# The edge pass of a graph network: running counts by group in one bank, ranks in one run, scatters by pair of tiles

**Profiler page.** How to read it: one execution, slowest core, us unless ns; L and a number is a source line. 1 busy time by engine, 2 the same in 40 slices (tenths; PEclk the granted TensorE clock), 3 DMA queues, 4 the chain that set the end, 5 groups by cost and what they waited for, 6 DMA issues and landing times. The chain is left out here.

```text
span 12484.4 us, 143001 instructions
## 1 busy us (share of the span) xinstructions
PE 7052.7 (56%) x29033; PEld 4880.8 (39%) x29033; DVE 6560.5 (53%) x9541; ACT 2694.2 (22%) x5148; POOL 8088.7 (65%) x8098
## 2 busy tenths in 40 slices
PE   6677777777777775015555635333334533333398
PEld 5344444444444443015554213333333333333243
DVE  7788888888888886659997011111111111111212
ACT  0355555555555553101110001000000100000000
POOL 0677777777777775577777645777775577777500
PEclk9988888888888887556666866555555655555599
DMA  1566655555555558326666823111112311111176
GB/s 21 126 154 154 155 154 154 153 153 153 153 154 155 154 154 114 17 83 195 195 195 226 338 115 104 26 26 26 26 26 51 114 26 26 26 26 26 37 257 237
DMA packets 1025690, 1463.71 MB, mean 117 GB/s; under 512 B 514414, under 2 KB 728366, under 8 KB 1006625
## 3 DMA queue, kind: packets, MB, share of 16 engines
q1 hardware_dynamic: 633922, 1075.86, 28.5%
q0 software_dynamic: 284800, 382.51, 13.2%
q10 hardware_dynamic: 106848, 4.01, 1.0%
HBM read 947.67 MB, written 513.96 MB: 117 GB/s over the span
## 5 line engine op out<-in xcount | busy, mean ns | idle before, releaser
L1572 POOL DMA_INDIRECT l2s_got<-rel_d,all_grel x3232 | 3049.2, 943 | 1398.9 <-issue 863.0
L1589 PE MATMUL l2s_ps<-l2s_got,l2s_oh 128*128 128x65 f32 (+1 forms) x6464 | 1469.9, 420 | 2550.8 <-DMA l2s_got<-rel_d,all_grel 2550.8
L1589 PEld LDWEIGHTS l2s_ps<-l2s_got,l2s_oh 128*128 128x128 f32 x6464 | 1406.0, 330 | 2615.5 <-issue 2615.5
L882 PE MATMUL edge_z<-edge_w,edge_feats 128*128 128x512 f32 x3232 | 1996.8, 703 | 597.1 <-PEq L879 597.1
L1610 DVE TENSOR_TENSOR l2s_oh<-l2s_iota,all_dloc 128x1024 f32<-128x1024 f32 x404 | 494.7, 1225 | 3500.2 <-DVEq L1615 3499.8
L802 POOL DMA_INDIRECT rows_d<-edge_rows,edge_place x1624 | 1714.0, 1055 | 698.8 <-issue 494.7
L1286 POOL DMA_INDIRECT count_d<-counts_aval,counts_aidx x1568 | 1668.5, 1064 | 752.8 <-issue 528.8
L794 POOL DMA_INDIRECT edge_gath<-h_d,edge_idx x1624 | 1615.7, 995 | 494.9 <-issue 494.9
L1379 PE MATMUL at_ps<-at_msg,at_oh 128*128 128x128 f32 x3520 | 738.5, 395 | 698.6 <-PEq L1375 698.6
L885 PE MATMUL edge_z<-edge_products,edge_oh_dstT 128*128 x3232 | 1101.8, 427 | 0.0
L885 PEld LDWEIGHTS edge_z<-edge_products,edge_oh_dstT 128*128 128x128 f32 x3232 | 702.8, 217 | 944.5 <-issue 944.5
(11 more groups left out here) (396 smaller groups left out, 8343.5 us busy)
## 6 DMA issues: line engine op xcount, KB each, us to landing
at_rows<-rows_d SPq DMA_DIRECT2D x444, 528.0 KB
count_d<-edge_zero SPq DMA_DIRECT2D x202, 994.0 KB
l1s_cnt<-count_d SPq DMA_DIRECT2D x49, 3136.0 KB, 16.3
ch_cnt<-count_d SPq DMA_DIRECT2D x49, 1600.0 KB, 6.4
rel_d<-l2t_out SPq DMA_DIRECT2D x100, 768.0 KB, 3.3
ch_cnt<-count_d SPq DMA_DIRECT2D x49, 1536.0 KB, 6.1
edge_drow<-loc_d SPq DMA_DIRECT2D x203, 256.0 KB
edge_lrow<-low_d SPq DMA_DIRECT2D x203, 256.0 KB
```

What stands on the lines that cost most here:

```text
L882: pe.matmul(z[p % 2][:, t, :], feats[q][:, j * P:(j + 1) * P], w[:, :], start=True, stop=False, skip_group_check=True)
L1572: pool.indirect_dma_start(out=got[k % RING][:, j, 0:cols], out_offset=None, in_=table, in_offset=bass.IndirectOffsetOnAxis(ap=index[:, w:w ...
L1589: ins = pe.matmul(ps_flat[:, bass.ds(blocks[j], wide)], oh[q][:, j, :], got[r][:, j, 0:wide], start=False, stop=True, skip_group_check=True)
```

**Starting point.**

| | before |
|---|---|
| time, median of 3 | 12488.8 us (12484.84 to 12488.93) |
| profiled execution | 12487.1 us, span in the trace 12484.4 us |
| VectorE (DVE) busy, whole span | 6560.5 us (53%) |
| TensorE matmuls (PE) busy, whole span | 7052.7 us (56%) |
| GpSimd (POOL) busy, whole span | 8088.7 us (65%) |
| ScalarE (ACT) busy, whole span | 2694.2 us (22%) |
| gathers of the edge pass (L794) | x1624, mean 995 ns |
| scatters of the edge pass (L802) | x1624, mean 1055 ns |

**Task.**

```python
i, j = (edge_index[0], edge_index[1])            # src, dst
x_i = x[i]
x_j = x[j]
out_i = act(jnp.concatenate([x_i, edge_attr], -1) @ W).reshape(-1, HEADS, DIM)
out_j = act(jnp.concatenate([x_j, edge_attr], -1) @ W).reshape(-1, HEADS, DIM)
alpha = act((jnp.concatenate([out_i, out_j], -1) * att).sum(-1))
...                                              # batch norm of alpha over the edges, act
alpha = segment_softmax(alpha, i, N_NODES)
msg = out_j * alpha[:, :, None]
aggr = jax.ops.segment_sum(msg, i, num_segments=N_NODES)
out = aggr.mean(1) + bias
```

**Modification.**

- Running counts of a whole group are formed in one PSUM bank with nine slots: one fp32 matmul with the identity puts the carried counts into all of them, and each of eight matmuls adds a tile's counts to every later slot. One copy by ScalarE of 9x50 values takes the place of eight copies of 49.
- The places of a group's eight tiles are formed in one run on TensorE, right after the first pair's `outs`; the next group's counts come after the last pair. The transposes of the next group's gathered rows are moved ahead of the last pair.
- On VectorE the places are picked in the first pair, and the logits are added up and released pair by pair (four additions in the place of one).
- GpSimd gathers for the group after the next, eight in a row, and then scatters the current group's rows, two tiles at a time as a pair is released.
- The zeros for the count table are written in pieces of half the length, twice as many, from half the buffer.

In this diff the semaphores' declarations are left out.

```diff
--- before.py
+++ after.py
@@ -705,7 +705,7 @@
     soft = [e.sb(f"soft{p}", [P, 2, WIDE]) for p in TWO]
     prod = e.sb("prod", [P, 2, WIDE])
     dots = e.sb("dots", [P, G, 2 * HEADS])
-    upto = [e.sb(f"upto{q}", [P, NB]) for q in TWO]
+    upto = e.sb("upto", [P, G + 1, NB])
     same = e.sb("same", [P, G, P], BF16)
     earlier = [e.sb(f"earlier{q}", [P, G, P], BF16) for q in TWO]
     pick = e.sb("pick", [P, G, NB])
@@ -716,32 +716,33 @@
     z = [e.ps(f"z{p}", [P, 2, WIDE]) for p in TWO]
     at = e.ps("at", [P, 512])
     at_hi = at[:, 0:G * NB].rearrange("p (g b) -> p g b", b=NB)
-    nxt = e.ps("nxt", [P, 512])
+    counted = e.ps("counted", [P, 512])
+    runs = counted[:, 0:(G + 1) * NB].rearrange("p (g b) -> p g b", b=NB)
     att_ps = e.ps("att_ps", [P, 2, OUTJ])
-    ZERO = -(-NU * LD // (P * 8 * GROUPS))
+    ZERO = -(-NU * LD // (P * 16 * GROUPS))
     zero = e.sb("zero", [P, ZERO])
-    count_parts = net.count_d[0:8 * GROUPS * P * ZERO].rearrange("(n p k c) -> n p k c", p=P, k=4, c=ZERO)
-    assert 8 * GROUPS * P * ZERO <= NU * LD + EP
+    count_parts = net.count_d[0:16 * GROUPS * P * ZERO].rearrange("(n p k c) -> n p k c", p=P, k=8, c=ZERO)
+    assert 16 * GROUPS * P * ZERO <= NU * LD + EP
     zero_made, cleared = net.sem("edge_zero_made"), net.sem("edge_cleared")
     edge_tiles = a["edge_t"].rearrange("d (n e) -> d n e", e=P)
...
     with nc.Block() as block:
@@ -778,40 +779,41 @@
                 for q in TWO:
                     load_group((it * 2 + q + 1) * G, 1 - q)
                     sp.dma_start(count_parts[bass.ds(it * 2 + q, 1), :, :, :].rearrange("n p k c -> (n p) k c"),
-                                 zero[:, None, :].to_broadcast([P, 4, ZERO])).then_inc(cleared, 16)
+                                 zero[:, None, :].to_broadcast([P, 8, ZERO])).then_inc(cleared, 16)
             sp.wait_ge(cleared, 16 * 2 * GROUPS)
         @block.gpsimd
         def _(pool):
-            pool.iota(place[1][:, :].bitcast(I32), [[P, G]], base=EP, channel_multiplier=1).then_inc(spare_made, 1)
-            pool.wait_ge(rows_ready, 1)
-            pool.wait_ge(spare_made, 1)
-            pool.dma_start(net.spare_d[0], rows[1][:, 0, 0:1]).then_inc(scattered[0], 16)
-            def gather(q):
-                pool.wait_ge(idx_ready, 1).then_inc(idx_ready, -1)
-                for j in range(G):
+            pool.wait_ge(rows_cleared, 1)
+            for q in TWO:
+                pool.dma_start(net.spare_d[q], rows[q][:, 0, ROW - 1:ROW]).then_inc(scattered[q], 16)
+            def gather(q, tiles):
+                for j in tiles:
                     pool.indirect_dma_start(
                         out=gath[q][:, j * D:(j + 1) * D], out_offset=None, in_=net.h0_d,
                         in_offset=bass.IndirectOffsetOnAxis(ap=idx[q][:, j:j + 1], axis=0)
                     ).then_inc(gathered[q], 16)
-            def scatter(q):
+            def scatter(q, tiles):
                 pool.wait_ge(rows_ready, 1).then_inc(rows_ready, -1)
-                for j in range(G):
+                for j in tiles:
                     pool.indirect_dma_start(
                         out=net.rows_d, out_offset=bass.IndirectOffsetOnAxis(ap=place[q][:, j:j + 1], axis=0),
                         in_=rows[q][:, j, :], in_offset=None).then_inc(scattered[q], 16)
-            gather(0)
+            for q in TWO:
+                pool.wait_ge(idx_ready, 1).then_inc(idx_ready, -1)
+                gather(q, range(G))
             with Loop(nc, pool, GROUPS):
                 for q in TWO:
-                    gather(1 - q)
-                    scatter(1 - q)
-            scatter(1)
-            pool.wait_ge(scattered[0], 16 + 16 * G * GROUPS)
-            pool.wait_ge(scattered[1], 16 * G * (GROUPS + 1))
-            pool.wait_ge(gathered[0], 16 * G * (GROUPS + 1))
+                    pool.wait_ge(idx_ready, 1).then_inc(idx_ready, -1)
+                    gather(q, range(G))
+                    for p in range(HALF):
+                        scatter(q, (2 * p, 2 * p + 1))
+            for q in TWO:
+                pool.wait_ge(scattered[q], 16 + 16 * G * GROUPS)
+                pool.wait_ge(gathered[q], 16 * G * (GROUPS + 1))
         @block.scalar
         def _(s):
@@ -822,9 +824,9 @@
                 s.wait_ge(blocks_free, 1).then_inc(blocks_free, -1)
                 s.copy(item[q][:, 1, :], net.row_item[:, 1, bass.ds(w0, G)]).then_inc(blocks_listed, 1)
-            def save(j):
-                s.wait_ge(moved, 1).then_inc(moved, -1)
-                s.copy(upto[j % 2][:, 0:NBU], nxt[:, 0:NBU]).then_inc(saved, 1)
+            def save():
+                s.wait_ge(group_counted, 1).then_inc(group_counted, -1)
+                s.copy(upto[:, :, :], runs).then_inc(group_saved, 1)
             def turn(q):
                 pairs = feats[q][0:D, :].rearrange("p (i t e) -> p i t e", t=2, e=P)
@@ -833,39 +835,37 @@
                     ins = s.copy(pairs[:, :, t, :], tp[t * D:(t + 1) * D, :, :])
                 ins.then_inc(feats_ready, 1)
-            def softplus_tail(soft, z, ready, j=None, last=None):
-                s.activation(soft, z, ACT.Exp).then_inc(exp_made, 1)
-                if j is not None:
-                    save(j)
-                if last is not None:
-                    save(last)
+            flat = lambda x: x[:, :, :].rearrange("p t f -> p (t f)")
+            def raise_z(p):
+                s.wait_ge(z_ready, 1).then_inc(z_ready, -1)
+                s.activation(flat(soft[p % 2]), flat(z[p % 2]), ACT.Exp).then_inc(exp_made, 1)
+            def log_soft(p):
                 s.wait_ge(exp_made, 1).then_inc(exp_made, -1)
-                s.activation(soft, soft, ACT.Ln, bias=1.0).then_inc(ready, 1)
-            flat = lambda x: x[:, :, :].rearrange("p t f -> p (t f)")
-            def tail(p, j=None, last=None):
-                s.wait_ge(z_ready, 1).then_inc(z_ready, -1)
-                if p == HALF - 1:
-                    s.sem_inc(feats_free, 1)
-                softplus_tail(flat(soft[p % 2]), flat(z[p % 2]), soft_ready, j, last)
+                s.activation(flat(soft[p % 2]), flat(soft[p % 2]), ACT.Ln, bias=1.0).then_inc(soft_ready, 1)
+            s.activation(upto[:, G, NBU:NB], net.part[:, :], ACT.Copy, bias=float(EP)).then_inc(exp_made, 1)
+            s.wait_ge(exp_made, 1).then_inc(exp_made, -1)
+            s.copy(upto[:, G, 0:NBU], net.first[:, :]).then_inc(group_saved, 1)
             ids(0, 0)
             ids(G, 1)
-            for k in TWO:
-                s.activation(upto[k][:, NBU:NB], net.part[:, :], ACT.Copy, bias=float(EP))
             turn(0)
+            save()
             with Loop(nc, s, GROUPS) as it:
                 for q in TWO:
-                    save(0)
-                    tail(0, 1, 2)
+                    raise_z(0)
                     ids((it * 2 + q + 2) * G, q)
-                    save(3)
-                    tail(1, 4)
-                    save(5)
-                    tail(2, 6, 7)
+                    log_soft(0)
+                    raise_z(1)
+                    log_soft(1)
+                    raise_z(2)
+                    log_soft(2)
                     turn(1 - q)
-                    tail(3)
+                    raise_z(3)
+                    s.sem_inc(feats_free, 1)
+                    save()
+                    log_soft(3)
         @block.tensor
         def _(pe):
@@ -887,28 +887,35 @@
                                         skip_group_check=True)
                 ins.then_inc(z_ready, 1)
-            def running(q, j):
-                if j == 0:
-                    pe.wait_ge(src_onehots, 1).then_inc(src_onehots, -1)
-                    pe.wait_ge(at_free, 1).then_inc(at_free, -1)
-                pe.matmul(at_hi[:, j, :], earlier[q][:, j, :], many[:, :], start=True, stop=False,
-                          skip_group_check=True)
-                pe.wait_ge(saved, 1).then_inc(saved, -1)
-                ins = pe.matmul(at_hi[:, j, :], oh_loT[q][:, j * P:(j + 1) * P], upto[j % 2][:, :],
-                                start=False, stop=True, skip_group_check=True)
-                if j == G - 1:
-                    ins.then_inc(at_ready, 1)
-                pe.matmul(nxt[:, 0:NBU], oh_lo[q][:, :, j], oh_hi[q][:, 0:NBU, j], start=False, stop=False,
-                          skip_group_check=True).then_inc(moved, 1)
-            pe.matmul(nxt[:, 0:NBU], net.ident[:, :], net.first[:, :], start=True, stop=False,
-                      skip_group_check=True).then_inc(moved, 1)
+            def ranks(q):
+                pe.wait_ge(src_onehots, 1).then_inc(src_onehots, -1)
+                pe.wait_ge(at_free, 1).then_inc(at_free, -1)
+                pe.wait_ge(group_saved, 1)
+                for j in range(G):
+                    pe.matmul(at_hi[:, j, :], earlier[q][:, j, :], many[:, :], start=True, stop=False,
+                              skip_group_check=True)
```

(98 more changed lines are left out.)

**Outcome.** The edit cost 1.4% of the run time.

| | before | after |
|---|---|---|
| time, median of 4 | 12488.03 us (12484.84 to 12488.93) | 12662.72 us (12647.64 to 12680.54) |
| ratio, 95% interval | | 1.0141 (1.0129 to 1.0153) |
| span in the trace | 12484.4 us | 12645.4 us |

The account below looks back on a forecast made before the run. After the change GpSimd's indirect DMAs alone were to set an edge-pass group at 21.3 us, from 22.2 us. Nine tenths of its 184 us of waits, 165 us, come off 12488.03 us: 12323 us, range 12255 to 12420 us.

Parts of the forecast that it names:

- TensorE's counts: Edge pass, TensorE: 17.0 us of matmuls in a group; wider ones for the counts fit into the 5 us it stands.
- way to a slower kernel: Edge pass: ranks and counts make TensorE the limit at reduced clock, first pair's places late; group +0.8 us, 12650 us; slower 0.08.
- The eight round trips of the counts: Edge pass, count copies between TensorE and ScalarE that delay the Ln: taken out; VectorE stood 2.3 us a group for softplus.
- VectorE's added work: Edge pass, VectorE: three more small additions, at most 0.19 us each, so 0.6 us; a group in about 20.5 us.
- The gain of 165 us: Edge pass, GpSimd's waits for finished rows: 0.9 us times 202 groups is 184 us; nine tenths taken, 165 us.

**Why the prediction was wrong.**

**What bounds the kernel.** The prediction held GpSimd and VectorE to be near their limit, with 21.3 and 19.9 us of a 22.2 us group, and this was right. GpSimd's work stayed: with the change kept and its counts made short, GpSimd was busy or between two indirect DMAs for 21.2 us of a group.

**The step that failed: TensorE's counts.** The prediction said that the wider matmuls for the counts would fit into the 5 us that TensorE stood in each group. Both their length and their place were wrong. They took 4.1 us, 3.33 of it in eight small bf16 matmuls that read every eighth element of a one-hot, 1.72 ns for a column; with contiguous columns it was 0.37 ns. The Trainium skill (Advanced Engine Details and Errata, SBUF Cachelines) states that SBUF has lines of 16 bytes and that accesses which each hit a different line pay a penalty. The two layouts here, with columns 16 and 2 bytes apart, agree with that; no run tried a step between them. And TensorE's idle time was no room for the counts: TensorE stands 3.1 to 3.5 us waiting for VectorE to free a buffer of `z` ahead of the last pair, while the counts come after the last pair. There they hold up ScalarE's copy of the counts, the last Ln behind that copy, and the next group's first pair.

**The main cause, shown.** With one edit and all the rest of the change kept, a copy on idle ScalarE that lets the same matmuls read contiguous columns, the eight took 0.98 us and the kernel 12384.2 us, 0.9918 (0.9902 to 0.9935) of the kernel before, where the change as made took 1.0141 (1.0129 to 1.0153). The strided reads cost 279 us: the whole loss of 175 us, and a gain of about 100 us that the rest of the change brings. Over the whole edge pass VectorE's wait for the softplus fell with it from 351 to 99 us, which is most of the 279. Moving the last Ln ahead of the copy, with the counts left long, gave only 43 us: the delay came out at the next group's first pair instead.

**What the clock adds.** The forecast had no term for TensorE's clock; only its way to a slower kernel named it. In three of four groups of the changed kernel (nine in a row were read) the last pair's matmuls ran at a granted clock of 0.60 to 0.64, and there VectorE waited 1.6 us; in the fourth they ran at 1.00, and with the same 3.33 us of counts behind them VectorE did not wait. With the counts made short, VectorE did not wait in a group at 0.62 either, and 0.36 us in one at 0.50. So the long counts use up the slack that a last pair at the lower clock needs. No run held the clock up with the counts left long.

**The eight round trips of the counts.** The prediction counted on VectorE's 2.3 us of waits for the softplus going away with them. They did go, but one long trip took their place, and 1.7 us of a group remained at that wait, 1.2 of it at the last pair. With contiguous counts 0.4 us remained, 0.3 of it a wait of 0.64 us once in two groups at which the Ln had long ended.

**VectorE's added work.** 0.6 us were forecast, and busy time rose by 0.7 us, to 20.6. But VectorE now also stands 0.7 us of a group at other places, 0.3 of it in waits for results that it has just made, as of an addition for the reduction before it; the prediction had put that at nothing. Together these 1.4 us are more than the 0.6 us by which the wait for the softplus got shorter, and so a group grew by 0.8 us. They alone would not have made the change slower: the version with the counts copied by ScalarE keeps all of them and is faster than the kernel before. Four additions in the place of one left the kernel before at 12487.8 us, 1.0008 (0.9998 to 1.0017), since they were paid from its waits. And a version in which VectorE itself wrote the one-hot in the contiguous layout, with 0.9 us more work for VectorE in a group but short counts, was 110 us faster than the change.

**The gain of 165 us.** It was over-sized even without the counts: then 101 us were measured. GpSimd was to lose nine tenths of its 0.9 us of waits in a group, and still waited 0.5 us (24.2 us over 46 groups), since VectorE's 20.5 us of work and 1.2 us of standing add up to 21.7 us, just above GpSimd's 21.2. That VectorE was the limit there is read from these sums; no run tested it.

**The other side.** The prediction's way to a slower kernel, 12650 us by TensorE as the limit with late places in the first pair, came close to the measured 12662.7 us, and it named TensorE and its reduced clock. But the places were not late: VectorE shows no wait at their pick. The time was lost behind the last pair, by counts that are long at full clock after a pair at the lower one. So that the two numbers are near each other is in part luck.

**What to carry to other kernels.**

Idle time of an engine is room for new work only at the point of its order where it stands: ask what it waits for there, and what then comes behind the new work. Price a matmul by how its moving operand lies in memory and not by its column count alone; two lengths of the same instruction give the cost of a column. Look at several turns of a loop before one is taken for all: here one in four had the long counts and no wait. Before an order is changed back, try the same order with the one slow instruction made short.

**What was not expected of the hardware.**

- The same bf16 matmuls cost 1.72 ns a column with columns 16 bytes apart and 0.37 ns with contiguous ones, with a broadcast operand in both. The profile models where a matmul ends; all eight together took 3.33 and 0.98 us. The kernel before held a hint: its 49 strided columns took 0.25 us and 50 contiguous ones 0.19 to 0.20 us, too short for the slope to show.
- VectorE wrote 400 bf16 values in 0.41 us along its layout and in 2.02 us across it (100 bytes apart); ScalarE turned 392 values in 0.89 us with a copy that reads them 16 bytes apart and writes them in a row.
- In the changed kernel TensorE's granted clock was 0.60 in the 4.3 us after it had stood 3.48 us, and 1.00 in the 4 us after that. How long it had stood doesn't decide it alone: with the counts made short, the clock after a stand of 3.49 us was 0.62 in one group and 1.00 in another.
